# TensorE's loop over batches in norm and projection written out, ahead of the attention loop

### What is the reference?

```python
q = (xq @ wq.T + bq).reshape(Bq, Tq, H, hd).transpose(0, 2, 1, 3)
k = (xkv @ wk.T + bk).reshape(Bq, Tk, H, hd).transpose(0, 2, 1, 3)
v = (xkv @ wv.T + bv).reshape(Bq, Tk, H, hd).transpose(0, 2, 1, 3)
scores = jnp.einsum('bhqd,bhkd->bhqk', q, k) / jnp.sqrt(jnp.asarray(hd, xq.dtype))
scores = scores + bias[None]
attn = jax.nn.softmax(scores, axis=-1)
out = jnp.einsum('bhqk,bhkd->bhqd', attn, v)
```

### Which lines change?

TensorE's loop over the batches in norm and projection is written out: its body stands seven times in the program, where it stood once inside a hardware loop. TensorE executes the same matmuls and waits in the same order; the loop's register work and its jumps fall away. All that follows in TensorE's program, the attention loop among it, lies further on. The programs of the other engines are not touched.

```diff
             norm(0)
             spread_deviation(0)
             pe.wait_ge(s_weights, 16)
-            with hinted_loop(nc, pe, 0, B - 1) as b:
+            for b in range(B - 1):
                 norm(b + 1)
                 project(b)
                 spread_deviation(b + 1)
```

### What did one profiled run look like?

The page is one execution under the profiler, slowest core; times in us unless marked ns, Lnnn a source line. Parts: engine busy times, 40 slices in busy tenths (PEclk is TensorE's granted clock), DMA queues, the critical chain, the costliest instruction groups (busy, mean ns, idle before and its releaser), DMA issues. The chain is left out here.

```text
span 4892.8 us, 187135 instructions
## 1 busy us (share of the span) xinstructions
PE 4356.9 (89%) x70882; PEld 2370.5 (48%) x70882; DVE 3544.1 (72%) x7484; ACT 3036.7 (62%) x5455; POOL 1352.8 (28%) x2290
## 2 busy tenths in 40 slices
PE   5669999999999999999999999999978886799968
PEld 1225555555555555555555555555533434534436
DVE  6668888888888888888888888888852224577522
ACT  2337777777777777777777777777764342134422
POOL 5643232332323323233232322323212222300000
PEclk7769999999999999999999999999989997689978
DMA  4631111111111111111111111111113232201012
GB/s 138 160 80 46 41 40 49 37 44 46 41 45 39 46 44 37 49 38 42 43 44 40 40 49 35 45 44 40 35 41 109 86 110 65 56 14 39 21 40 65
DMA packets 204001, 259.91 MB, mean 53 GB/s; under 512 B 121003, under 2 KB 162011, under 8 KB 203090
## 3 DMA queue, kind: packets, MB, share of 16 engines
q0 software_dynamic: 91136, 145.97, 11.7%
q1 hardware_dynamic: 112082, 102.51, 7.8%
HBM read 183.82 MB, written 61.86 MB: 50 GB/s over the span
## 5 line engine op out<-in xcount | busy, mean ns | idle before, releaser
L679 DVE CUSTOM_DVE_ANT_0 a_ps<-a_ps,strip 121x722 f32<-121x722 f32 (+1 forms) x3072 | 2747.1, 931 | 484.9 <-PE a_ps L730 369.2
L819 ACT ACTIVATE probs<-b_ps 121x482 f32<-121x482 f32 (+3 forms) x4608 | 2477.6, 571 | 806.7 <-PE b_ps L748 480.9
L745 PE MATMUL b_ps<-queries,keys 111*32 111x482 bf16 (+3 forms) x18432 | 1830.9, 371 | 136.9 <-issue 96.1
L730 PE MATMUL a_ps<-keys,queries 108*32 108x361 bf16 (+1 forms) x24576 | 1568.7, 324 | 56.2 <-DMA v_in<-d_v 30.5
L759 PE MATMUL o_ps<-probs,values 121*32 121x361 f32 x12288 | 1241.6, 470 | 0.4 <-ACT probs L819 0.4
L730 PEld LDWEIGHTS a_ps<-keys,queries 108*32 108x32 bf16 (+1 forms) x24576 | 593.4, 97 | 642.9 <-DVE tops L679 361.8
L745 PEld LDWEIGHTS b_ps<-queries,keys 111*32 111x32 bf16 (+1 forms) x18432 | 560.4, 97 | 618.8 <-ACT probs L819 273.4
L748 PE MATMUL b_ps<-band,ident 96*32 96x284 bf16 (+40 forms) x8704 | 659.3, 248 | 0.0
L562 POOL DMA_DIRECT2D queries<-d_qp x384 | 223.7, 582 | 1336.7 <-PEq L789 1304.6
L759 PEld LDWEIGHTS o_ps<-probs,values 121*32 121x32 f32 x12288 | 384.8, 112 | 172.4 <-issue 1.8
L679 DVE DVE_READ_ACCUMULATOR2_ANT tops<- 121x1 f32 (+1 forms) x3072 | 432.0, 141 | 0.0
(11 more groups left out here) (263 smaller groups left out, 3234.2 us busy)
## 6 DMA issues: line engine op xcount, KB each, us to landing
band<-d_band POOLq DMA_DIRECT2D x128, 213.0 KB, 3.0
queries<-d_qp POOLq DMA_DIRECT2D x384, 67.7 KB, 2.7
keys<-d_kp POOLq DMA_DIRECT2D x384, 67.7 KB, 2.8
strip<-in_line POOLq DMA_DIRECT2D x48, 328.0 KB, 3.8
keys<-d_step POOLq DMA_DIRECT2D x128, 101.5 KB, 3.2
d_att<-result SPq DMA_DIRECT2D x512, 11.3 KB
d_vc<-c_vc SPq DMA_DIRECT2D x24, 257.1 KB
x_vals<-d_vc SPq DMA_DIRECT2D x8, 771.4 KB
```

The source lines that it names most:

```text
L679: nc.vector.tensor_tensor_reduce(out=block_ps, in0=block_ps, in1=strip[i][0:rows, x0:x0 + HALF].rearrange("p (c x) -> p c x", c=2), scale= ...
L730: last = nc.tensor.matmul(a_ps[p:p + w, 2 * half + c, 0:KC], queries[j][0:A_ROWS, KT * t + p:KT * t + p + w], keys[j][0:A_ROWS, HALF * hal ...
L745: last = nc.tensor.matmul(b_ps[p:p + w, c, 0:QL[c]], keys[j][0:ROWS, KT * t + p:KT * t + p + w], queries[j][0:ROWS, QS[c]:QS[c] + QL[c]], ...
L819: nc.scalar.activation(probs[0:rows, t % 2, QS[c]:QS[c] + QL[c]], b_ps[0:rows, c, 0:QL[c]], ACT.Exp).then_inc(exp_out, 1)
```

### How fast was the old version?

| | |
|---|---|
| time, median of 3 runs | 4908.56 us (4901.74 to 4912.13) |
| profiled execution: time, span | 4894.44 us, 4892.8 us |
| mean granted TensorE clock | 0.934 |
| busy over the span: TensorE matmul, VectorE, ScalarE | 89%, 72%, 62% |
| TensorE busy, 0 to 300 us of the span | 47.49 + 65.68 + 41.43 = 154.6 us |
| TensorE busy, 1000 to 3500 us | 2384 us of 2500 |
| idle before the L745 matmuls, whole span | 136.9 us, of it 96.1 us "issue" |
| instructions fetched by DMA | 612 packets, 10.03 MB, and 171 packets, 1.40 MB |

### What was expected?

The prediction took TensorE to bound the attention loop, over 60% of the time; from 4908 us, 30 jumps each 0.7 us shorter make 20 us less, 4888 us, with a range of 4800 to 4960 us.

### What happened to the run time?

Change in run time: -2.4%.

| | before | after |
|---|---|---|
| median | 4909.08 us (4901.74 to 4912.13, 4 runs) | 4792.39 us (4787.56 to 4796.36, 4 runs) |
| profiled execution, span | 4892.8 us | 4791.5 us |
| mean granted TensorE clock | 0.934 | 0.942 |
| TensorE matmul busy | 4356.9 us | 4318.4 us |

The ratio is 0.9764, with a 95% interval of 0.9747 to 0.9781: 116.7 us less, outside the range and far beyond the forecast of 20 us.

What follows compares the result with a forecast made beforehand.

Steps and rivals of the forecast that it cites:

- The first stage ends where it ended: Norm and projection: TensorE's matmuls wait 65.4 us for VectorE's centring, so writing out the loop should leave the stage's end unchanged.
- The wait called issue at each pass is the jump back: Attention loop: TensorE's 2.8 to 3.3 us wait each pass is the jump back; its length can depend on the loop's address.
- The stall drags the clock down: Attention loop: behind the stall the granted clock falls to 0.66 or 0.50 for up to 5 us.
- The bound of 177 us: Attention loop: with no stall and no clock dip, 30 x 5.9 = 177 us less, 4732 us.
- Likeliest the stall shrinks by 0.4 us: Attention loop: stall about 0.4 us shorter, 0.7 us with the clock dip, 30 times: 20 us less; faster had chance 0.42.
- The trace can't tell which way: Attention loop: the trace doesn't show whether moving its instructions against the fetched pieces lengthens or shortens the stall.
- The strongest way to the other side: Attention loop: stall 1 us longer, some 1.7 us with the clock for each of 30 jumps, 4960 us; slower had chance 0.33.

### Why was the prediction right in its mechanism and wrong in its size?

The main cause of the 116.7 us (4909.08 to 4792.39 us) is where TensorE's attention loop jumps back within the blocks of 256 instructions in which the program is fetched; a slot is an instruction's place in its block, 0 to 255. The body has 4263 instructions, 16.65 blocks. Before, its last few instructions spilled into an 18th block, the jump back stood near its beginning, and each of the 30 jumps took 3.5 us. The written-out batch loop moved the attention loop by 685 instructions, which put the jump near slot 177 of a 17th block, where it takes 1.4 us. Three comparisons show it:
- The loop over batches left as it was, and the attention loop placed so that it jumps back at slot 246 of the 17th block: 4769 us, and no such wait. Placed 14 slots further, so that it jumps back at slot 4 of the 18th: 4896 us, a ratio of 1.0004 to the kernel before, with the same waits (96.4 us of issue, against 95.9) and jumps of 3.6 us.
- The written-out loop kept and the attention loop put at a bad place: 4967 us. Writing out has no gain of its own.
- 20 instructions added ahead of the jump: with the jump at slot 246 of the 17th block 4890 us, at slot 10 of the 18th 5007 us, which is 117.6 us, the size of the change.

Point by point:
- *The first stage ends where it ended, for TensorE isn't its limit.* Right: the attention's matmuls behind their first wait start at 282.82 us before and 282.80 us after.
- *The wait called issue at each pass is the jump back, and its length depends on the place.* Right. It goes by how deep in its block the jump stands. With the body as it is, the jump itself took 3.6 us at slot 4, 3.2 at 110, 2.5 at 140, 1.7 at 166 and 0.47 at 246 (medians), and the gap of the matmuls behind it went from 3.0 us to none. So between slots 110 and 166 a slot is worth some 27 ns, and from 4 to 110 hardly anything. A pass of 100.4 us for 4263 instructions is 23.5 ns for each, so 246 slots are, as an estimate, 5.8 us of work in that block ahead of the jump and 4 slots are 0.1 us: time in which the head's block can be brought. In all traces but the one with the added instructions and the jump at slot 246, a fetch packet begins 2.3 to 2.9 us ahead of the jump's end. Before, that is 1.0 us behind its beginning, after the change 1.1 us ahead of it, and with the jump at slot 246 2.2 us ahead. That this packet is the head's block is inferred from these times; the trace has no addresses. The Trainium skill ("Runtime: NRT & Kernel Launch", Instruction fetch mechanics) says that the program is refilled in blocks of 16 KiB, and that a taken branch whose target is not in the window waits for a DMA fetch. The traces agree: 612 packets make 10.03 MB, and the stalls sit at the jump.
- *The stall drags the clock down.* Right. Behind it the granted clock was 0.66 and 0.50, now 1.00, and the same 70882 matmuls are busy 38.5 us less.
- *The bound of 177 us, 5.9 us for each of 30 jumps.* It held, but was too wide: it took a pass without stall for four units of 24.6 us, 98.4 us, and with the jump at slot 246 a pass took 99.6 us. From the 103.9 us of the stage's median that is 4.3 us each, 129 us in 30. The change got 116.7 us, and the best place that was tried 138 us in its own comparison (4907.03 to 4769.04 us).
- *Likeliest the stall shrinks by 0.4 us, 0.7 us with the clock, 20 us in all.* This is the step that failed. It took a small step between two bounds, with no row behind it. Measured are 103.9 to 100.4 us for a pass, 3.5 us each, 105 us in 30; the gap went from 3.0 to 0.65 us (medians), which is 2.4 us less and not 0.4, and the dip of the clock went with it. The outcome isn't a little more or less around the present stall. Between slots 4 and 246 it is anything from all of it to nothing, and the kernel before stood at the worst end of the single stall: at slot 4 its time is reproduced.
- *The trace can't tell which way.* Only partly true. The trace of before has 18 fetches in a pass for a body of 16.65 blocks, so one block more than 17, the least that can hold it. That leaves 90 to 255 for its head. Moving it by 173 slots brings it to slot 7 to 89, and so to 17 blocks, from 83 of these 166 slots. That the wait was a single one, at the first matmul and with no second gap at a block's end behind it, spoke against a late head. Heads at slots 200 and 230 show that second gap, 56 and 26 instructions into the body, which is where their block ends, and make the kernel 2% and 1.3% slower than before.
- *The strongest way to the other side, 4960 us, with a longer stall.* The new place could have done that, though not by a longer first stall: the head at slot 230 gave 4967 us by two gaps in each pass, of 1.6 us and of 2.4 us (medians).

Left open is the order in which the fetcher asks for the next block and for the head's, and what the hint at the top of the loop does in it: every run kept that hint. By the estimate of 23.5 ns a slot the packet read as the head's begins 3.0 to 3.6 us behind the entry into the jump's block where the jump stands at slots 110 to 246, and 1.1 us behind it at slot 4. Why it is so isn't known.

### What carries over to other kernels?

In a long hardware loop on the critical engine, read the gap called issue ahead of the body's first instruction, and count the fetch packets of a pass against the length of its body in machine instructions (fp32 matmuls count twice). Place the loop so that the jump back stands late in its block and the head isn't near the end of its own; here that made 2.8% with no other edit, and 14 slots were worth 127 us. The trace shows it most directly in the duration of the loop's own COMPARE_BRANCH instruction. Any edit ahead of such a loop, or a few instructions more in its body, can move it back. So compare variants with the loop pinned, or the place will be taken for the effect of the edit.

### What was not expected of the hardware?

- An fp32 matmul of this kernel (113 or 121 rows, 361 columns) stands in the trace as two weight loads and two matmuls. A count by the source's matmuls gave 3879 instructions where the traces have 4263, and put the jump back at a wrong slot in four expectations.
- Twenty semaphore increments in a row in TensorE's program start 0.15 us apart and take 3.0 us, with a gap of 2.06 us between matmuls in the middle of the body and of 2.75 us ahead of the jump back. Together with what follows from them that is some 120 us of the kernel's time in 31 passes (4769 to 4890 us with the jump at the same slot).
- The same jump back of one loop took from 0.36 to 3.6 us (medians), by its slot, and 0.09 us where it left the loop.
